# First layer's scores: two float32r parts in three products, on two 64-row tiles

## The diff under test

Q and K are kept as two float32r parts (high, low) in place of three bf16 parts, with three part-products (high-high, high-low, low-high) on 48 rows, and the pad row and two maxima rows beside them (51). Even key blocks use the upper 64-row tile of TensorE, odd ones the lower; the queries are loaded twice, once for each tile. Masks are made of two 64-row parts. Pass 2 takes a pair of key blocks at a time, one exponential reads both, and P·V takes a pair of blocks at a time. The ring is of 4 heads, VectorE alone cuts the maxima, and A is multiplied into Wq once in place of into Q for each tile. A head's load has 10 transfers instead of 6, its constant rows 6 instead of 2, its maxima 4 instead of 3. The constants in `order` are changed too (a switch to or from P·V is taken as 150 ns).

```diff
-Q_PARTS = (0, 0, 0, 1, 2, 1)
-K_PARTS = (0, 1, 2, 0, 0, 1)
-PAD_ROW = len(Q_PARTS) * HD0
+N_PARTS = 2
+HI, LO = range(N_PARTS)
+PAD_ROW = 3 * HD0
 STK = PAD_ROW + 1
-AUG = STK + 3
-RING = 6
-NPT = 4
+AUG = STK + N_PARTS
+RING = 4
+NPT = 3
+PAIRS = NBLK // 2
+assert AUG <= HALF
 
...
+    ITEMS = [(u, x) for u in range(ALL.n) for x in ((KI, VI, MI, QI) if u == 0 else (KI, VI, QI))]
...
+                    if x == MI:
                         pe.wait_ge(mixed, 2 + DC)
-                    wait(pe, rest_q, u)
-                    for c in range(DC):
-                        mm = nc.tensor.matmul(PS[:, 4 + c], A[:, c], qsb[u % 2][:, c], start=True, stop=True)
-                    mm.then_inc(qt_ps, 1)
+                        for k in range(DC):
+                            for c in range(DC):
+                                nc.tensor.matmul(bank((u, x), 0)[:, k * D + c * P:k * D + (c + 1) * P], wq[:, c, chunk(k)], A[:, c],
+                                                 start=True, stop=True)
...
+    def width(q, j, half):
+
+        return P * max(0, min(4 * j + 3, (q - half) // 2) - 4 * j + 1)
+
+    def halves(q, j):
+
+        return sorted((half for half in range(2) if width(q, j, half)), key=lambda half: is_diag(q, j, half))
+
+    def is_diag(q, j, half):
+
+        return q % 2 == half and q // 8 == j
+
...
-    S2 = [(h, kt, g) for h in range(NH0) for kt in range(NBLK) for g in range(2) if 1024 * (g + 1) > kt * P]
...
+    S2 = [(h, m, qc) for h in range(NH0) for m in range(PAIRS) for qc in range(4) if (qc + 1) * T0 > 2 * m * P]
     S2_AT = {key: x for x, key in enumerate(S2)}
-    PV = [(h, kt) for h in range(NH0) for kt in range(NBLK)]
+    PV = [(h, m) for h in range(NH0) for m in range(PAIRS)]
...
+                by_parity = lambda ap: ap.rearrange("r (e two c) -> two r e c", two=2, c=P)
+                spread = lambda ap: ap.rearrange("r (e c) -> r e c", c=P)
+
                 def load(h):
                     rows = slice(h * HD0, (h + 1) * HD0)
                     q, k = core.qk_parts[0], core.qk_parts[1]
                     qs, ks, done = QS[h % RING], KS[h % RING], stack_in[h % RING]
-                    sp.dma_start(qs[0:3 * HD0, :], q[0:1, rows, :].broadcast_to([3, HD0, S])).then_inc(done, 16)
-                    sp.dma_start(ks[0:3 * HD0, :], k[:, rows, :]).then_inc(done, 16)
-                    sp.dma_start(qs[3 * HD0:5 * HD0, :], q[1:3, rows, :]).then_inc(done, 16)
-                    sp.dma_start(ks[3 * HD0:4 * HD0, :], k[0, rows, :]).then_inc(done, 16)
-                    sp.dma_start(qs[5 * HD0:6 * HD0, :], q[1, rows, :]).then_inc(done, 16)
-                    sp.dma_start(ks[4 * HD0:6 * HD0, :], k[0:2, rows, :]).then_inc(done, 16)
+                    for half in range(2):
+                        at = HALF * half
+                        sp.dma_start(qs[at:at + 2 * HD0, :].bitcast(F32), q[HI:HI + 1, rows, :].broadcast_to([2, HD0, S])).then_inc(done, 16)
+                        for x, part in enumerate((HI, LO, HI)):
+                            sp.dma_start(spread(ks[at + x * HD0:at + (x + 1) * HD0, :].bitcast(F32)), by_parity(k[part, rows, :])[half]).then_inc(done, 16)
+                        sp.dma_start(qs[at + 2 * HD0:at + 3 * HD0, :].bitcast(F32), q[LO, rows, :]).then_inc(done, 16)
 
                 def maxima(h):
 
                     sp.wait_ge(m_sb, h + 1)
-                    for j in range(3):
-                        dst = QS[h % RING][STK + j:STK + j + 1, :].rearrange("o (q c) -> o q c", c=P)
-                        sp.dma_start(dst, mrow[h % 2][j * NBLK:(j + 1) * NBLK, :]).then_inc(m_in[h % 2], 16)
+                    for half in range(2):
+                        for part in range(N_PARTS):
+                            row = HALF * half + STK + part
+                            sp.dma_start(spread(QS[h % RING][row:row + 1, :].bitcast(F32)), mrow[h % 2][:, part].bitcast(F32)).then_inc(m_in[h % 2], 16)
 
                 def rows(p):
 
-                    sp.dma_start(KS[p][PAD_ROW:AUG, :], stack_rows[PAD_ROW:AUG, 0]).then_inc(rows_in[p], 16)
-                    sp.dma_start(QS[p][PAD_ROW:STK, :], stack_rows[PAD_ROW:STK, 1]).then_inc(rows_in[p], 16)
+                    for half in range(2):
+                        at = HALF * half
+                        sp.dma_start(spread(KS[p][at + PAD_ROW:at + STK, :].bitcast(F32)), pad_row[:].bitcast(F32).rearrange("r (e two c) -> r two e c", two=2, c=P)[:, half]).then_inc(rows_in[p], 16)
+                        sp.dma_start(KS[p][at + STK:at + AUG, :].bitcast(F32), one_rows[:].bitcast(F32)).then_inc(rows_in[p], 16)
+                        sp.dma_start(QS[p][at + PAD_ROW:at + STK, :].bitcast(F32).rearrange("o (a c) -> o a c", a=2), one_rows[:].bitcast(F32)).then_inc(rows_in[p], 16)
 
...
-                        dve.wait_ge(m_sb, h + 1)
+                        dve.wait_ge(p1_ps, slot + 1)
+                        wait(dve, m_in[h % 2], N_MAX * (h // 2))
+                        t = PS[0:NBLK, P1B + slot % P1_RING, 0:P]
+                        nc.vector.tensor_copy(mrow[h % 2][:, HI], t).then_inc(m_hi, 1)
+                        dve.wait_ge(m_hi, h + 1)
+                        nc.vector.tensor_tensor(mrow[h % 2][:, LO], t, mrow[h % 2][:, HI].bitcast(F32), ALU.subtract).then_inc(m_lo, 1)
+                        dve.wait_ge(m_lo, h + 1)
                         dve.sem_inc(p1_read, 1)
+                        dve.sem_inc(m_sb, 1)
                         continue
-                    w = min(T0, (q + 1) * P - j * T0)
...
+                    for half in halves(q, j):
+                        w = width(q, j, half)
+                        dve.wait_ge(p1_ps, slot + 1)
+                        nc.vector.tensor_reduce(mx[h % 2][:, q, 2 * j + half:2 * j + half + 1], PS[:, P1B + slot % P1_RING, 0:w],
+                                                AX_X, ALU.max).then_inc(p1_read, 1)
+                        slot += 1
+                    if q == NBLK - 1 and j == 1:
...
+                        nc.vector.tensor_reduce(neg[h % 2][:, 0:NBLK], mx[h % 2][:], AX_X, ALU.max, negate=True).then_inc(neg_s, 1)
...
-                for x, (h, kt, g) in enumerate(S2):
+                for x, (h, m, qc) in enumerate(S2):
                     act.wait_ge(s_ps, x + 1)
-                    wait(act, pv_done, NBLK * h + kt - NPT + 1)
-                    lo = first_query(kt, 1024 * g) - 1024 * g
-                    src = PS[:, SB + 2 * (x % 2):SB + 2 + 2 * (x % 2)].rearrange("p a t -> p (a t)")
-                    nc.scalar.activation(PT[kt % NPT][:, 1024 * g + lo:1024 * (g + 1)], src[:, lo:1024],
+                    wait(act, pv_done, PAIRS * h + m - NPT + 1)
+                    lo, at = first_query(m, qc), SB + 2 * (x % 2)
+                    nc.scalar.activation(PT[(PAIRS * h + m) % NPT][:, :, lo:(qc + 1) * T0], PS[:, at:at + 2, lo - qc * T0:T0],
                                          ACT.Exp).then_inc(exp_done, 1)
-                    if h and (kt, g) == SUMS_AT:
+                    if h and (m, qc) == SUMS_AT:
...
+                tile = lambda half, k: slice(HALF * half, HALF * half + k)
+
                 def pass1(x):
                     h, q, j = P1[x]
+                    slot = SLOT[x]
                     if x == P1_FIRST[h]:
                         pe.wait_ge(stack_in[h % RING], N_IN * (h // RING + 1))
-                        pe.wait_ge(rows_in[h % RING], 32)
-                    wait(pe, p1_read, x - P1_RING + 1)
-                    ps = PS[:, P1B + x % P1_RING]
+                        pe.wait_ge(rows_in[h % RING], N_ROWS)
                     if q is None:
-                        pe.wait_ge(part_s, 3 * (h + 1))
-                        nc.tensor.transpose(ps.bitcast(BF16)[:, 0:P], mparts[h % 2][:].rearrange("p a q -> p (a q)"),
-                                            core.identb[:]).then_inc(p1_ps, 1)
+                        wait(pe, p1_read, slot - P1_RING + 1)
+                        pe.wait_ge(neg_s, h + 1)
+                        nc.tensor.transpose(PS[:, P1B + slot % P1_RING, 0:P], neg[h % 2][:], core.ident[:]).then_inc(p1_ps, 1)
                         return
                     qs, ks = QS[h % RING], KS[h % RING]
-                    w = min(T0, (q + 1) * P - j * T0)
-                    diag = j == q // 4
-                    if diag:
-                        nc.tensor.matmul(ps[:, w - P:w], core.lower[:], core.mask[:, ABOVE], start=True, stop=True)
-                    nc.tensor.matmul(ps[:, 0:w], qs[0:STK, q * P:(q + 1) * P], ks[0:STK, j * T0:j * T0 + w],
-                                     start=not diag, stop=True, skip_group_check=diag).then_inc(p1_ps, 1)
+                    for half in halves(q, j):
+                        wait(pe, p1_read, slot - P1_RING + 1)
+                        ps, w, diag = PS[:, P1B + slot % P1_RING], width(q, j, half), is_diag(q, j, half)
+                        if diag:
+                            for part in range(2):
```

(132 more changed lines are left out.)

276 lines of the change are left out of this document (131 added, 145 removed).

## The program it belongs to

```python
Q = (x @ Wq.T + bq).reshape(b, s, H, hd)          # H = 16 heads, hd = 16
K = (x @ Wk.T + bk).reshape(b, s, H, hd)
V = (x @ Wv.T + bv).reshape(b, s, H, hd)
Qt = jnp.einsum('bqhf,hfg->bqhg', Q, W_cross)
scores_cross = jnp.einsum('bqhd,bkhd->bhqk', Qt, K)
...
scores = (gt * scores_cross + (1.0 - gt) * scores_conv) * scale
scores = jnp.where(causal[None, None], scores, -jnp.inf)
attn = jax.nn.softmax(scores, axis=-1)
out = jnp.einsum('bhqk,bkhd->bqhd', attn, V).reshape(b, s, H * hd)
```

## Baseline

| what | us |
|---|---|
| measured, median of 3 (lowest to highest) | 1793.62 (1793.23 to 1803.76) |
| profiled execution, its own time | 1798.39 |
| its span (slowest core, core 3) | 1796.6 |
| TensorE busy | 1551.7 (86%) |
| VectorE busy | 954.2 (53%) |
| ScalarE busy | 670.3 (37%) |
| A times Q in the projection, L714, 16 fp32 instructions | 7.5 |
| first matmul of the scores starts at | 123.7 |

### Profiler output for the unedited kernel

How to read it: one execution, slowest core, us unless ns; L and a number is a source line. 1 busy time by engine, 2 the same in 40 slices (tenths; PEclk the granted TensorE clock), 3 DMA queues, 4 the chain that set the end, 5 groups by cost and what they waited for, 6 DMA issues and landing times. The chain is left out here.

```text
span 1796.6 us, 30337 instructions; the slowest of 8 cores (1778.9 to 1796.6 us)
## 1 busy us (share of the span) xinstructions
PE 1551.7 (86%) x12576; PEld 1008.6 (56%) x12576; DVE 954.2 (53%) x1837; ACT 670.3 (37%) x1212; POOL 39.7 (2%) x118
## 2 busy tenths in 40 slices
PE   6733999999999866999999999987896689788986
PEld 2610333333333243899988999845895345485556
DVE  5633888888883026943449343285111454455536
ACT  3610656565657703111102111156222344424433
POOL 0200000000000000000000000000000000000000
PEclk9855999999999958999999999999998898989879
DMA  5231001010100031211112111020794200200001
GB/s 176 95 114 65 19 25 39 25 40 24 41 6 7 7 96 30 73 51 59 48 29 65 59 59 48 19 73 5 197 232 115 94 1 1 83 17 1 1 6 56
DMA packets 75425, 98.75 MB, mean 55 GB/s; under 512 B 12348, under 2 KB 61852, under 8 KB 75063
## 3 DMA queue, kind: packets, MB, share of 16 engines
q1 hardware_dynamic: 71762, 95.16, 18.1%
q10 hardware_dynamic: 3558, 2.17, 0.4%
HBM read 85.94 MB, written 11.06 MB: 54 GB/s over the span
## 5 line engine op out<-in xcount | busy, mean ns | idle before, releaser
L934 DVE TENSOR_REDUCE a0s_mx<-PS 128x1 f32<-128x512 f32 (+2 forms) x608 | 342.3, 618 | 95.4 <-PE PS L982 89.9
L957 ACT ACTIVATE a0s_PT<-PS 128x1024 f32<-128x1024 f32 (+7 forms) x384 | 277.6, 762 | 227.9 <-PE PS L999 181.6
L982 PE MATMUL PS<-a0s_KS,a0s_QS 97*128 97x512 bf16 (+2 forms) x608 | 200.9, 374 | 0.6 <-DVE a0s_mx L934 0.4
L999 PE MATMUL PS<-a0s_QS,a0s_KS 100*128 100x512 bf16 (+3 forms) x640 | 172.6, 346 | 29.7 <-DMA a0s_QS<-a0s_mrow 28.0
L1015 PE MATMUL PS<-a0s_PT,a0s_VU 128*17 128x384 f32 (+3 forms) x1856 | 183.2, 416 | 0.0
L1256 PE MATMUL PS<-f_B,f_w_hi 128*128 128x448 f32 x384 | 143.7, 374 | 20.8 <-DVE f_B L514 14.3
L1297 ACT ACTIVATE f_tmp<-PS,f_sh 128x448 f32<-128x448 f32 x64 | 40.6, 634 | 279.3 <-PE PS L1258 279.3
L1257 PE MATMUL PS<-f_B,f_w_hi 128*128 128x448 f32 x384 | 142.5, 371 | 0.0
L1258 PE MATMUL PS<-f_B,f_w_lo 128*128 128x448 f32 x384 | 142.4, 371 | 0.0
L1598 PE MATMUL PS<-strip,lc_R 128*12 128x64 f32 x4608 | 106.5, 263 | 13.8 <-DMA strip<-kpad 7.3
L1256 PE MATMUL PS<-f_A,f_w_hi 128*128 128x448 f32 x320 | 117.8, 368 | 0.0
(11 more groups left out here) (256 smaller groups left out, 2336.3 us busy)
## 6 DMA issues: line engine op xcount, KB each, us to landing
strip<-kpad SPq DMA_DIRECT2D x32, 792.0 KB, 7.5
f_raw<-in_h SPq DMA_DIRECT2D x32, 512.0 KB, 3.5
qk_parts<-a0p_parts SPq DMA_DIRECT2D x24, 256.0 KB, 3.0
f_raw<-in_w SPq DMA_DIRECT2D x16, 256.0 KB, 2.7
a0s_QS<-qk_parts SPq DMA_DIRECT2D x16, 192.0 KB
a0s_KS<-qk_parts SPq DMA_DIRECT2D x16, 192.0 KB
a_wqkv<-in_wqkv SPq DMA_DIRECT2D x2, 1536.0 KB, 9.7
f_w<-in_l_w SPq DMA_DIRECT2D x2, 1364.0 KB
```

The source lines that it names most:

```text
L934: nc.vector.tensor_reduce(mx[h % 2][:, q, j:j + 1], ps[:, 0:w], AX_X, ALU.max).then_inc(p1_read, 1)
L957: nc.scalar.activation(PT[kt % NPT][:, 1024 * g + lo:1024 * (g + 1)], src[:, lo:1024], ACT.Exp).then_inc(exp_done, 1)
L982: nc.tensor.matmul(ps[:, 0:w], qs[0:STK, q * P:(q + 1) * P], ks[0:STK, j * T0:j * T0 + w], start=not diag, stop=True, skip_group_check=dia ...
L999: mm = nc.tensor.matmul(ps[:, lo - qc * T0:T0], KS[h % RING][:, kt * P:(kt + 1) * P], QS[h % RING][:, lo:(qc + 1) * T0], start=not diag, s ...
```

## Measured

Slower: a run takes 7.1% more time than it did.

| | before | after |
|---|---|---|
| median of 4 executions (lowest to highest), us | 1798.5 (1793.23 to 1803.76) | 1929.73 (1925.0 to 1932.24) |
| ratio, with its 95% interval | | 1.0715 [1.068, 1.075] |
| span of the traced execution, us | 1796.6 | 1929.4 |
| first matmul of pass 1 / last sums of the scores, us | 123.7 / 625.9 | 126.0 / 756.7 |
| P.V and sums, us a head | 27.6 | 36.4 |

The last row is the distance of first and last sums over 15 heads, here (625.9 - 211.6) / 15 and (756.7 - 210.4) / 15. The last sums come 130.8 us later and the span is 132.8 us longer, so nearly all of the loss lies in the score stage.

A forecast was written before the change was run, and what follows sets the result against it. TensorE bounded the score stage before, VectorE would bound it next. From 1793.6 us, 59 less for the score stage, 12 more for the first pass 2's wait and 8 less for the projection gave about 1740 us, range 1708 to 1778.

The forecast's parts named there:

- the work of the passes shrinks: Score stage, passes 1 and 2: with two row tiles side by side, a pass costs 8,960 columns in place of 17,024.
- VectorE is the next bound, and with imperfect overlap a head takes 24.5 us: Score stage: VectorE's maxima take 21.4 us a head, added reductions 1.5 to 2; with imperfect overlap 24.5.
- TensorE needs 20 to 22 us a head: Score stage: both passes, masks and eight turns of P·V need about 20 to 22 us of TensorE a head.
- The other 4 us of a head before are gaps around 16 turns of P.V; the change has eight: Score stage before: of 28.3 us a head, columns explain 24.2; the other 4 are gaps around P·V turns.
- Pass 2 no longer trails by three heads; the tail is 25 us: End of score stage: TensorE has slack, so 15 heads of 24.5 and a tail of 25 make about 393 us.
- The start costs 12 us more and the projection gives 8 back: Before the score stage: first pass 2 waits for 64 transfers instead of 48, 10 to 15 us; projection returns about 8.
- pass 2 of the kernel before begin near 174 us: Start of pass 2 in the kernel before: near 174 us, after a stall behind the loads.
- The strongest way to a slower time: tiles that don't overlap, 1820 us: Score stage: float32r matmuls don't overlap, TensorE stays at about 30 us a head; slower by over 1% had 0.08.

## Review

### Why the prediction was wrong, and the main cause

The forecast was 1740 us; 1929.73 was measured, against 1798.5 before. What was right is that the work of the passes shrinks: two 64-row tiles do run side by side. Of 172 pairs of pass-2 matmuls of 512 columns at full clock, 78 start within 7 ns of each other and the rest 47 to 142 ns apart, all less than the 215 ns that lie at least between the starts of two such matmuls in the kernel before, on the whole array; with both halves of every pair put on one tile no pair started so close, and the kernel took 2111.1 us. The Trainium skill, "TensorEngine Tiling (Array Packing)", Tiling Modes, Key Properties, says that different tiles can load weights and multiply in parallel. The trace agrees, by the same 78 pairs.

**The main cause** is the order in which TensorE's work is listed. A head of the changed kernel takes 37.5 us (its repetition in the trace): 27.1 us in which pass 2, P.V and part of pass 1 are mixed, and then 10.4 us of pass 1 alone, in which ScalarE has nothing to do and VectorE is busy in 8.81 of 9.90 us. The longest work of another engine is VectorE's 22.8 us in that head, so the two stretches add up where they should overlap. The kernel before has no such stretch. With nothing changed but this order, pass 2 and P.V spread evenly over pass 1, the kernel took 1844.52 and 1854.98 us in place of 1929.73: 75 to 85 of the lost 131 us.

```profile
430.26 0.13 PEld L1032 LDWEIGHTS PS<-above,lower 64*128 64x128 bf16 x2 [0.46 <-DVE a0s_mx L980]
430.26 0.39 PE L1032 MATMUL PS<-above,lower 64*128 64x128 bf16 x2
430.35 0.66 PEld L1034 LDWEIGHTS PS<-a0s_KS,a0s_QS 49*128 49x128 f32 x2
430.42 1.20 PE L1034 MATMUL PS<-a0s_KS,a0s_QS 49*128 49x512 f32 x2
431.19 0.13 PEld L1032 LDWEIGHTS PS<-above,lower 64*128 64x128 bf16 x2 [0.18 <-DVE a0s_mx L980]
...
433.39 0.58 PE L1052 MATMUL PS<-a0s_QS,a0s_KS 51*128 51x256 f32 x2 [1.28 <-DMA a0s_QS<-a0s_mrow]
```

These lines of the changed kernel's timeline (start, duration in us) are the end of the stretch of pass 1 alone: the weight loads of each item wait for one of VectorE's reductions, the matmuls last of all for the maxima to come back by DMA, and no other work is done between.

The order costs in two ways. TensorE stands idle: between 200 and 600 us it waits 14.0 us for the maxima, 11.7 for VectorE and 9.2 for ScalarE, 3.3 us a head. And its clock falls to half, which costs 2.5 us a head, as the heads show that kept the full clock in a run with extra matmuls in the gaps (24.6 us in place of 27.1 for the mixed stretch). Together that is less than the 9 us by which a head grew. The rest is time in which TensorE is shown busy: 90% of a head, some 34 us, where the forecast had 20 to 22.

The steps of the prediction, one by one:

- *VectorE is the next bound, and with imperfect overlap a head takes 24.5 us.* This step failed: 36.4 us a head were measured. It added up each engine's work and assumed that all else fits under the longest sum. VectorE's sum was right (353.0 us, 22 a head), but it was busy in only 62% of 300 to 400 us. A pair of tiles takes two of the three banks of pass 1, so a second pair can't be ahead in full, and TensorE has to wait for VectorE in turn. Of the 704 matmul groups of pass 1 in the changed kernel, 197 start within 66 ns after the end of the reduction that frees their bank, against 34 of 624 before. That more banks would mend it was not tried.
- *TensorE needs 20 to 22 us a head.* This failed too. With the order spread and VectorE's maxima halved, the clock was 0.98 and a head still took 28.5 us, against 27.6 of the kernel before. One term that the sum left out is measured: reading only the upper 16 bits of each operand took 25 us off the changed kernel's time and 13 to 24 off that of the spread order. A float32r load of 128 columns takes 188 ns in the median and the bf16 load of before took 98. The Trainium skill, "TensorE: Matmul & The Clock Gate", Weight-path perf modes, says that the fast weight load isn't used for FP32 input. The profile lists the float32r operands as f32, and the two durations fit that, but no run here shows whether the bf16 loads were fast ones. Another term is seen in the trace: in the spread order 87 of 225 pairs of 512 columns at full clock start 215 ns or more apart, so they hardly overlap. How the rest of the difference splits between such pairs, changes of tile form, half-empty pairs and waits isn't settled.
- *The other 4 us of a head before are gaps around 16 turns of P.V; the change has eight.* Not borne out: with P.V mostly one key block at a time the changed kernel took 1938.05 us, so the pieces of two save 8 us in all, half a microsecond a head.
- *Pass 2 no longer trails by three heads; the tail is 25 us.* Right in kind: the last maxima come at 726.6 and the last sums of P.V at 756.7 us, 30 us apart, against 68 before. It gained nothing, since the steady part grew more.
- *The start costs 12 us more and the projection gives 8 back.* Both too large: the last store of the projection's parts was issued at 99.3 us instead of 103.3, so 4 came back. Pass 1 began at 126.0 us instead of 123.7, but pass 2 at 171.7 instead of 178.2, so more transfers to wait for didn't delay it, and the first sums of P.V came at 210.4 instead of 211.6. (The forecast had pass 2 of the kernel before begin near 174 us; a head of it takes 27.6 us by the sums, not 28.3.)
- *The strongest way to a slower time: tiles that don't overlap, 1820 us.* Not what happened; the loss came though they overlap, and no way to a time beyond 1820 us was named.

The half clock was the strongest rival: it is granted in 9 us of each mixed stretch. Extra matmuls raised the clock of 300 to 400 us from 0.77 to 0.97, and the kernel stayed 6.5% slower than before (1915.25 to 1932.36 us), in part because the extra matmuls cost time themselves. The low clock comes with the stretch of pass 1 alone, and its 2.5 us a head, some 38 us in all by estimate, may be up to half of what the spread order won (its clock was 0.91 in the same window). So the order is shown as the cause; how its gain splits between the clock and the waits is an estimate. Whether the spread order would also speed up the kernel before was not tried.

The spread order doesn't win back 46 to 56 us of the 131. In it, halving VectorE's maxima took off 42 to 52 us (1803.01), and narrow operands 13 to 24 (1831.15 us); these overlap and were not tried together. The further 60 us down to the forecast are those of TensorE's path, 28.5 us a head in place of 24.5.

### What to carry to other kernels

When engines exchange work through two or three banks and one of them follows a fixed order, a sum per engine is only a floor. Walk once through the order and ask, for each stretch, which engine is idle in it; if one kind of work stands alone, the stretches add up. Saving columns on the engine that holds the order helps only if what it then waits for is already there. A list of the order that was made by a model has to be read anew after each change, for stretches in which one kind of work stands alone.

### What was not expected of the hardware

- A weight load of 128 float32r columns takes 188 ns in the median (182 at least) in a 64-row tile, the bf16 load of before 98, although the float32r one fills half as many rows (49 against 97). The page of the changed kernel shows 142.7 us of such loads in pass 1 alone, that of the kernel before 56.4.
- TensorE's clock fell from 2.4 to 1.2 GHz once in each head, after the stretch of pass 1 alone began, and stayed there for 17 us in each 37.5, through 9 us in which TensorE was shown busy all the time. With 50 extra matmuls a head, busy for 7.0 us, the clock was 0.97 between 300 and 400 us, and a head still took 37.3 us.
